# Expert gates spread over partitions by repeated DMA reads instead of selection matmuls, in a pipelined convolution and expert kernel

## The edit

The gates of a pair, 8 experts by 1024 positions, are turned once in f32 to 128 by 128, stored to DRAM (64 KB), and read back. The ring has 7 buffers of 128 by 1024 and takes nine entries a pair: the first holds the gates as 8 rows in either half of the partitions (for the bias), each of the other eight holds one expert's gates, read by two DMAs that each repeat one row of 4 KB over 64 partitions. VectorE multiplies in place with the normalized tokens, which ScalarE copies once a pair to two banks of PSUM. An expert step is now one expert and 1024 positions, in four tiles of 64 by 64. Bias and experts 0 to 3 stand in one group in TensorE's order, experts 4 to 7 in another. The router's matmuls go from four to two, since the tokens are no longer kept in two doubled copies. VectorE's order of work is unchanged.

```diff
+        gate_mem = [nc.dram_tensor(f"gate_mem{n}", (P, P), F32, kind="Internal").ap() for n in range(2)]
...
-        dup_c = [[pair_tile(10 + 2 * n + p) for p in range(2)] for n in range(2)]
+        hat1_c = pair_tile(10)
+        ring = [pair_tile(11 + n) for n in range(3)] + [sb(f"gates{n}", [P, B, P]) for n in range(RING - 3)]
...
-        z_half = [sb(f"z_half{n}", [P, HALF]) for n in range(Z_BUFS)]
+        z_half = [ring[3 + n // 2][:, 4 * (n % 2):4 * (n % 2) + 4, :].rearrange("p b s -> p (b s)") for n in range(4)]
...
+        hat1_ps = banks[:, 2:4, :].rearrange("p a n -> p (a n)")
...
+            def ring_entry(m, t, par):
+
+                q, n = t - L_EXPERT, (par - L_EXPERT) % 2
+                if not runs(q):
+                    return
+                j = ENTRIES * q + m
+                tile, rows = ring[j % RING], gate_mem[n].rearrange("(e f b) s -> e f (b s)", e=N_E, f=2)
+                wait(sp, s_ex, j - RING + 1)
+                for f in range(2):
+                    count, src = (N_E, rows[:, f, :]) if m == 0 else (C, rows[m - 1, f:f + 1].to_broadcast([C, PAIR_COLS]))
+                    sp.dma_start(tile[C * f:C * f + count, :, :].rearrange("p b s -> p (b s)"), src
+                                 ).then_inc(s_ring[j % RING], 16)
+
             def iteration(t, par):
+                q, n = t - L_GATE, (par - L_GATE) % 2
+                if runs(q):
+                    sp.wait_ge(s_gate_c, q + 1)
+                    wait(sp, s_ex, ENTRIES * (q - 1))
+                    sp.dma_start(gate_mem[n], gate_c[:, :]).then_inc(s_gate_mem, 16)
+                    sp.wait_ge(s_gate_mem, 16 * (q + 1))
+                for m in range(4):
+                    ring_entry(m, t, par)
+                q, n = t, par
+                if runs(q) and not (isinstance(q, int) and q == 0):
+                    wait(sp, s_x1, 2 * (q - 1))
+                    sp.dma_start(x_t[n][:, :, :], x_pairs[q]).then_inc(s_x_loaded[n], 16)
                 q, n = t - L_X3, (par - L_X3) % 2
                 if runs(q):
                     sp.wait_ge(s_x3, 2 * (q + 1))
@@ -360,15 +389,15 @@
                     for p in range(2):
                         sp.dma_start(kept_pairs[q][:, :, p, 0:C], x3_t[n][:, :, C * p:C * p + C]
                                      ).then_inc(s_kept_x[n], 16)
-                q, n = t, par
-                if runs(q) and not (isinstance(q, int) and q == 0):
-                    wait(sp, s_x1, 2 * (q - 1))
-                    sp.dma_start(x_t[n][:, :, :], x_pairs[q]).then_inc(s_x_loaded[n], 16)
+                for m in range(4, 7):
+                    ring_entry(m, t, par)
                 q = t - L_LOGIT
                 if runs(q):
                     sp.wait_ge(s_hat[3], q + 1)
                     for p in range(2):
                         sp.dma_start(kept_pairs[q][:, :, p, C:ROW], hat3[:, p::2, :]).then_inc(s_kept_hat, 16)
+                for m in range(7, ENTRIES):
+                    ring_entry(m, t, par)
 
             all_iterations(iteration)
...
-                by_batch = lambda ap: ap.rearrange("p (b f) e -> p b (f e)", f=2)
-                steps = 6
+                steps = 2
                 gp.wait_ge(s_share, q + 1)
                 gp.tensor_tensor(gate[:, :, :], first[:, :, :], spread_over(rs[7][:, :], N_E), ALU.mult
                                  ).then_inc(s_gp, 1)
                 gp.tensor_tensor(rest[:, :, :], second[:, :, :], spread_over(rs[8][:, :], N_E), ALU.mult
                                  ).then_inc(s_gp, 1)
                 gp.wait_ge(s_gp, steps * q + 2)
-                wait(gp, s_gate_ptr, 2 * q)
-                copies = [gate_part[:, :, n::PARTS, :] for n in range(PARTS)]
-
-                def for_copies(n, ap):
-                    return by_batch(ap[:, :, :]).unsqueeze(2).to_broadcast(copies[n].shape)
-
-                gp.tensor_tensor(copies[0], for_copies(0, gate), for_copies(0, rest), ALU.add).then_inc(s_gp, 1)
-                gp.wait_ge(s_gp, steps * q + 3)
-                gp.tensor_tensor(gate[:, :, :], gate[:, :, :], rest[:, :, :], ALU.add).then_inc(s_gp, 1)
-                gp.wait_ge(s_gp, steps * q + 4)
-                gp.tensor_tensor(by_batch(rest[:, :, :]), by_batch(gate[:, :, :]), gate_part[:, :, 0, :],
-                                 ALU.subtract).then_inc(s_gp, 1)
-                gp.tensor_tensor(copies[1], for_copies(1, gate),
-                                 gate_part[:, :, 0:1, :].to_broadcast(copies[1].shape), ALU.subtract).then_inc(s_gp, 1)
-                gp.wait_ge(s_gp, steps * q + 6)
-                gp.tensor_tensor(copies[2], for_copies(2, rest), gate_part[:, :, 1:2, :].to_broadcast(copies[2].shape),
-                                 ALU.subtract).then_inc(s_gate_part, 1)
+                wait(gp, s_gate_ptr, q)
+                by_expert = lambda ap: ap[:, :, :].rearrange("p (b f) e -> p e f b", f=2)
+                gp.tensor_tensor(gate_tok[:, :, :, :], by_expert(gate), by_expert(rest), ALU.add
+                                 ).then_inc(s_gate_tok, 1)
...
-            def dup_evac(hb, t, par):
-
-                q, n = t - L_ROUTE, (par - L_ROUTE) % 2
-                if not runs(q):
-                    return
-                free_again(act, s_z, 2 * G_STEPS, q)
+            def hat1_evac(hb, t, par):
+
+                q = t - L_ROUTE
+                if not runs(q):
+                    return
+                wait(act, s_route_mm, q)
+                wait(act, s_hat1_ps, 2 * q)
                 act.wait_ge(s_dup_tr, 2 * q + hb + 1)
-                for p in range(2):
-                    for copy in range(2):
-                        nc.scalar.activation(halves(dup_c[n][p][C * copy:C * copy + C, :, :], hb),
-                                             turn_ps[hb][C * p:C * p + C, :], ACT.Copy).then_inc(s_dup_c, 1)
+                nc.scalar.activation(halves(hat1_c, hb), turn_ps[hb], ACT.Copy).then_inc(s_dup_c, 1)
+
+            def hat1_to_psum(t, par):
+
+                q = t - L_EXPERT
+                if not runs(q):
+                    return
+                act.wait_ge(s_dup_c, 2 * (q + 1))
+                wait(act, s_z, N_E * q)
+                for hb in range(2):
+                    nc.scalar.activation(banks[:, 2 + hb, :], halves(hat1_c, hb), ACT.Copy).then_inc(s_hat1_ps, 1)
...
-                free_again(act, s_g, 2 * G_STEPS, q)
-                for hb in range(2):
-                    act.wait_ge(s_gate_ptr, 2 * q + hb + 1)
-                    nc.scalar.activation(gate_c[n][:, HALF * hb:HALF * hb + HALF],
-                                         turn_ps[hb].bitcast(BF16)[:, 0:HALF], ACT.Copy
-                                         ).then_inc(s_gate_c, 1)
+                q = t - L_GATE
+                if not runs(q):
+                    return
+                wait(act, s_gate_mem, 16 * q)
+                act.wait_ge(s_gate_ptr, q + 1)
+                nc.scalar.activation(gate_c[:, :], turn_ps[0][:, 0:P], ACT.Copy).then_inc(s_gate_c, 1)
...
             def scaled(k, t, par):
 
-                q, n = t - L_EXPERT, (par - L_EXPERT) % 2
-                if not runs(q):
-                    return
-                for p in range(2):
-                    step = 2 * G_STEPS * q + 2 * k + p
-                    dve.wait_ge(s_g, step + 1)
-                    wait(dve, s_ex, step - (Z_BUFS - 1))
-                    nc.vector.tensor_tensor(z_half[(2 * k + p) % Z_BUFS][:, :], g_ps[p], halves(dup_c[n][p], k // EPAIRS),
-                                            ALU.mult).then_inc(s_z, 1)
+                q = t - L_EXPERT
+                if not runs(q):
+                    return
+                j = ENTRIES * q + 1 + k
+                dve.wait_ge(s_hat1_ps, 2 * (q + 1))
+                dve.wait_ge(s_ring[j % RING], 16 * ring_loads(j))
+                z = ring[j % RING][:, :, :].rearrange("p b s -> p (b s)")
+                nc.vector.tensor_tensor(z, hat1_ps, z, ALU.mult).then_inc(s_z, 1)
...
-                for p in range(2):
-                    for hb in range(2):
-                        at = E2 * (2 * p + hb)
-                        last = mm(turn_ps[0][at:at + E2, :], router_sb[:, :], halves(dup_c[n][p], hb),
-                                  start=True, stop=True, tile_position=(0, at))
+                for hb in range(2):
+                    last = mm(turn_ps[0][E2 * hb:E2 * hb + E2, :], router_sb[:, :], halves(hat1_c, hb),
+                              start=True, stop=True, tile_position=(0, E2 * hb))
                 last.then_inc(s_route_mm, 1)
 
             def route_turn(t, par):
@@ -1187,57 +1183,46 @@
                 pe.wait_ge(s_route_c, q + 1)
                 take_turn(1, s_route_sb, 2 * (q + 1))
                 for i in range(4):
-                    last = turn(turn_ps[1][:, P * i:P * i + P], route_c[:, P * i:P * i + P], ident[:, :])
+                    last = turn(turn_ps[1][:, 2 * E2 * i:2 * E2 * i + 2 * E2], route_c[:, P * i:P * i + P],
```

(163 more changed lines are left out.)

40 lines of the change are left out of this document (15 added, 25 removed).

## The program it belongs to

```python
def _L0_ffn_ref(x, router_w, router_b, expert_w, expert_b):
    router_probs = jax.nn.softmax(x @ router_w + router_b, axis=-1)
    top_p, top_i = jax.lax.top_k(router_probs, K)            # K = 2 of E = 8
    top_p = top_p / jnp.sum(top_p, axis=-1, keepdims=True)
    expert_out = jnp.einsum('bnd,edc->bnec', x, expert_w) + expert_b
    gathered = jnp.take_along_axis(expert_out, top_i[..., None], axis=2)
    return jnp.einsum('bnk,bnkc->bnc', top_p, gathered)
...
x = x + _L0_conv_ref(_ln_c(x), L0_conv_W)
t = t + _L0_ffn_ref(_ln_t(t), L0_ffn_router_w, L0_ffn_router_b, L0_ffn_expert_w, L0_ffn_expert_b)
x = x + _L1_conv_ref(_ln_c(x), L1_conv_W)
t = t + _L1_ffn_ref(_ln_t(t), L1_ffn_gate_w, L1_ffn_gate_b, L1_ffn_weight1, L1_ffn_weight2)
```

## The kernel as it stood

| | |
|---|---|
| time, median of 3 (lowest, highest) | 1474.42 us (1473.08, 1474.63) |
| profiled execution: time, span | 1473.69 us, 1472.0 us |
| TensorE matmul busy | 1299.4 us (88%) |
| VectorE busy | 1178.3 us (80%) |
| GpSimd busy | 686.7 us (47%) |
| ScalarE busy | 584.1 us (40%) |
| DMA moved | 74.90 MB, mean 51 GB/s |

### Profiler output for the unedited kernel

One profiled execution on the slowest core, in us unless ns is written; L12 is line 12 of the kernel. 1 busy time (PEld: TensorE's weight loads), 2 busy tenths in 40 slices (PEclk: granted clock), 3 DMA queues, 4 the chain that ended last, 5 costly groups with the idle time before them and its releaser, 6 DMA issues.

```text
span 1472.0 us, 18607 instructions
## 1 busy us (share of the span) xinstructions
PE 1299.4 (88%) x5834; PEld 597.0 (41%) x5834; DVE 1178.3 (80%) x2620; ACT 584.1 (40%) x1118; POOL 686.7 (47%) x673
## 2 busy tenths in 40 slices
PE   2687999999999999999999999999999999885044
PEld 1333344444444444444444444444444444332023
DVE  2467788888888888888889988888888988762984
ACT  1333344444444444444444444444443454422210
POOL 1334454455455555455445545545554454332154
PEclk9899999999999999999999999999999999998557
DMA  1000112222221222222211122222212211114500
GB/s 50 15 18 17 29 43 54 58 58 58 58 58 47 54 58 58 58 58 58 58 46 47 40 56 58 58 58 58 51 50 58 58 44 43 43 45 103 116 24 15
DMA packets 208768, 74.90 MB, mean 51 GB/s; under 512 B 138493, under 2 KB 208189, under 8 KB 208669
## 3 DMA queue, kind: packets, MB, share of 16 engines
q1 hardware_dynamic: 207389, 72.10, 19.8%
q0 software_dynamic: 1024, 1.57, 0.3%
q10 hardware_dynamic: 256, 0.03, 0.0%
HBM read 22.84 MB, written 50.86 MB: 50 GB/s over the span
## 4 chain that ended last, share of the span: by engine, by line
PE 29%; issue 28%; POOL 27%; DVE 12%; ACT 3%; SPq 1%; POOLq 0%; DMA 0%; DVEq 0%; ACTq 0%
PE banks L1142 11%; PE banks L1239 8%; POOL hat_tiles L429 7%; PE banks L1116 4%; POOL hat_tiles L421 4%; POOL hat L421 4%; POOL hat L429 4%; DVE z_half L776 3%; PE banks L1228 3%; POOL gate_part L452 2%; ACT pair_tiles L559 2%; POOL gate_part L458 2%; POOL gate_part L461 1%; POOL ln_mean L413 1%; POOL rl L454 1%
## 5 line engine op out<-in xcount | busy, mean ns | idle before, releaser
L1142 PE MATMUL banks<-pair_tiles,conv_w 128*128 128x512 f32 x1260 | 618.2, 599 | 9.4 <-DVE pair_tiles L763 8.0
L776 DVE TENSOR_TENSOR z_half<-banks,pair_tiles 128x512 f32<-128x512 f32 x512 | 328.1, 683 | 80.4 <-PE banks L1228 80.2
L1142 PEld LDWEIGHTS banks<-pair_tiles,conv_w 128*128 128x128 f32 x1260 | 219.2, 192 | 184.6 <-issue 146.8
L1239 PE MATMUL banks<-z_half,expert_pair_w 128*64 128x512 f32 x1024 | 251.3, 610 | 2.1 <-DVE z_half L776 2.1
L429 POOL TENSOR_TENSOR hat<-hat,ln_rstd 128x1024 f32<-128x1024 f32 x64 | 121.7, 1902 | 213.2 <-DVE ln_rstd L744 213.2
L413 POOL TENSOR_TENSOR ln_mean<-ln_sum,one_over_c 128x16 f32<-128x16 f32 x128 | 28.3, 221 | 341.0 <-DVE ln_sum L723 341.0
L731 DVE TENSOR_REDUCE ln_var<-square 128x16 f32<-128x1024 f32 x128 | 155.2, 1213 | 19.4 <-ACT square L532 19.2
L1228 PE MATMUL banks<-gate_c,spread 128*128 128x512 bf16 x512 | 158.1, 386 | 11.5 <-DVE z_half L776 11.2
L559 ACT ACTIVATE pair_tiles<-banks 64x512 f32<-64x512 f32 x256 | 151.5, 592 | 23.4 <-PE banks L1116 14.8
L429 POOL TENSOR_TENSOR hat_tiles<-hat_tiles,ln_rstd 128x1024 f32<-128x1024 f32 x64 | 121.6, 1901 | 12.1 <-DVE ln_rstd L744 12.1
L537 ACT ACTIVATE ln_dev<-ln_var,eps 128x16 f32<-128x16 f32 x128 | 39.4, 308 | 216.2 <-DVE ln_var L731 215.4
(11 more groups left out here) (186 smaller groups left out, 1516.6 us busy)
## 6 DMA issues: line engine op xcount, KB each, us to landing
pair_tiles<-in_x SPq DMA_DIRECT2D x32, 512.0 KB, 5.1
out_x<-x_t SPq DMA_DIRECT2D x32, 512.0 KB, 3.3
kept_rows<-x_t SPq DMA_DIRECT2D x64, 256.0 KB, 4.8
kept_rows<-hat SPq DMA_DIRECT2D x64, 256.0 KB, 3.5
pair_tiles<-in_L_ffn_weight SPq DMA_DIRECT2D x1, 2080.0 KB
conv_w<-in_L_conv_W SPq DMA_DIRECT2D x4, 80.0 KB, 2.4
bias_rest<-in_L_ffn_expert_b ACTq DMA_DIRECT2D x16, 2.0 KB
conv_w<-in_L_conv_W SPq DMA_DIRECT2D x4, 64.0 KB, 2.5
```

What stands on the lines that cost most here:

```text
L776: nc.vector.tensor_tensor(z_half[(2 * k + p) % Z_BUFS][:, :], g_ps[p], halves(dup_c[n][p], k // EPAIRS), ALU.mult).then_inc(s_z, 1)
L1142: last = mm(conv_ps[l][:, :, lo:hi], conv_w[l][:, tap, :], src[:, :, lo + d:hi + d], start=(i == 0), stop=(i == len(SHIFTS) - 1))
L1239: mm(ffn_ps[hb][C * p:C * p + C, :], expert_pair_w[:, a, :], z_half[(2 * k + p) % Z_BUFS][:, :], start=False, stop=(a == EPAIRS - 1), skip ...
```

## A guess before measuring

TensorE was taken to set the pace: 39.35 us an iteration less 3.4 gives a floor of 36.0, plus 1.3 for stalls 37.3; 32 times 2.05 gains about 65 us, so 1409 us, range 1365 to 1510.

## Timing with the edit

The kernel now needs 23.7% more time.

The kernel takes 1824.33 us (median of four, 1821.19 to 1827.30) against 1474.53 us: ratio 1.237, 95% interval 1.235 to 1.240. That is 350 us more, or 10.9 us in each of the 32 iterations that carry experts.

A forecast was written before the change was run, and what follows sets the result against it.

The forecast's parts named there:

- TensorE's saving: On TensorE, 3.4 us of spread matmuls and about 0.5 of transposes removed, bias adds 0.5: net 3.4 us less an iteration.
- VectorE's load: VectorE needs 34.8 of 39.35 us an iteration; eight products of 1024 columns for sixteen of 512 save about half a microsecond.
- It fits, but not without stalls; I add 1.3 us: On the DMA engines, 16 us of reads beside 8 us already there fit an iteration; stalls add 1.3 us, giving 37.3.
- The way to the other side: Repeated reads streaming no faster than 512 KB in 3.5 us close a loop of 44 us, about 1620 us; slower 0.23.
- main sum: On the DMA engines, about 2 us of streaming for each 512 KB, so the reads fill 16 us an iteration.
- The loop through DRAM: New in each iteration: gates, store, read back, eight VectorE products, choice of experts, next gates; it reads 4 MB.

## Looking back

### Why the forecast of a gain was wrong

**The main cause.** In this kernel one DMA queue carries, in a fixed order, reads that VectorE must have and stores whose data no engine reads in the same iteration. The reads of the last two of nine ring entries stand behind a store that waits for GpSimd. Before the change the same store waited as well, 194.4 us in 400, but no engine waited for a DMA there. Now VectorE takes its last two products before it chooses experts, and TensorE needs that choice to go on. With only those two reads moved ahead of that store the kernel took 1590.6 us in place of 1824.3; with only the reads of entries 4 to 6 moved ahead of the load of x and the other stores, 1695.4 us; with both, 1560.0 us, against 1474.5 before the change. So 264 of the 350 us are the order of the queue, acting on a ring whose reads fill the DMA engines: their share is 1.05 at 235 GB/s where they are full, and with half of the bytes in the order as it was the kernel took 1669.2 us. The two are not additive terms. The first read behind the blocking store lands 7 us after its issue, since the 512 KB of the store and its own are then still to be moved; how the 234 us divide between the store's wait and these bytes no run shows.

**TensorE's saving: right as work.** The forecast took the selection matmuls off TensorE, expected four 64 by 64 tiles to cost no more than two of 128 by 64, and put the work of an iteration at 36.0 us. With the queue reordered and reads of 64 bytes, an iteration's work without waits and low clock was 35.3 us. Two expert steps took 1.77 us from start to start (922.87 to 924.64), against 1.87 us for the same work before (823.16 to 825.03). The Trainium skill says in "TensorEngine Tiling (Array Packing)", section "Tiling Modes", that different tiles can load weights and multiply in parallel; the trace agrees: sixteen instructions of 64 by 64 take 1.77 us, where four convolution instructions of the full 128 by 128 take 1.84.

**VectorE's load: right.** The forecast had the eight long products save about half a microsecond on the sixteen short ones. From start to start a long one takes 1.13 us and a pair of short ones took 1.21, so the eight save 0.6 us. VectorE was busy 262 of 400 us after the change, so its busy time was not the limit.

**"It fits, but not without stalls; I add 1.3 us": the step that failed.** The forecast compared the DMA engines' 24 us of work with an iteration's length and allowed 1.3 us for stalls above TensorE's 36.0. The measured iteration is 50.3 us (39.35 and 350 / 32), so 14.3 us stand in the place of the 1.3; about 8 of them are the order of the queue (264 / 32). The work of the DMA engines was 29 us (a share of 0.58 of 50.3 us), which still fits. But it can't spread over the iteration. The gates come at its start, seven buffers must serve nine entries, and the last reads must end before the choice. The queue waited 212.8 us in 600 for the next gates, with nothing to issue, and 110.8 us at the store ahead of the last reads. VectorE waited 129.3 us for the reads, about 10.8 us an iteration. The place of each read in the queue and what stands ahead of it was in the diff, and was not followed.

**The way to the other side: a loop, but too short and for a wrong reason.** The forecast's case for a slower kernel was a loop of 44 us and 1620 us if 512 KB took 3.5 us; in its main sum it took 2 us, an estimate without a measured read behind it. They take 2.2 us at 235 GB/s, or 2.6 us by the DMA engines' work (29.2 us, less 8.3 before, over eight reads; an estimate from the shares 0.58 and 0.21). The loop is longer all the same, 50.3 us, by the wait in the queue, by the landing times, and by TensorE's work behind the choice.

**The loop through DRAM: not the cause by itself.** With reads that wait for no gates the kernel still took 1722.1 us. Taking the round trip away left the load of x ahead of entries 4 to 6, where it waited 140.3 us in 600 for VectorE, the same store ahead of the last reads, and the ring as it was. With the queue reordered and reads of 64 bytes, where the round trip is still there, VectorE waits for its reads for under 5 us in the whole kernel. So once the queue is in order the trip without its bytes makes VectorE wait for almost nothing; reads without gates in that order were not run. Nor is it the repetition of a row: with 64 different rows the kernel took 1779.0 us.

**What was left out: idle time slows TensorE afterwards.** In an idle stretch of nine microseconds the granted clock fell from 1.00 to 0.50 of full speed, the 1.2 GHz of the two levels; it stayed there for the first four microseconds of work, and four convolution instructions took 3.54 us in place of 1.84. Over 600 to 1000 us the mean granted clock fell from 1.00 to 0.90. The Trainium skill, "TensorE: Matmul & The Clock Gate", Part 1, calls these two states a half and a full rate set by how busy TensorE has been; the trace agrees.

**The 85 us that reordering leaves.** Cutting the reads to 64 bytes takes 41 us of them; the expert steps at four places in TensorE's order, with full reads, take 27 us. Even with almost no bytes the kernel is 45 us above the one before. It saved about 4 us of TensorE's work an iteration and got it back as waits: in one iteration 4.07 us of waits and 1.7 us of low clock, in the next 5.69 us of waits at full clock, both 41.1 us long. The largest steady wait, 2.2 us for the hat tiles (the normalized rows that GpSimd makes for the first convolution), was not there before (0.2 us in 400). From the transpose that feeds VectorE and GpSimd to the one that takes their result it is 7.5 us before, in the changed kernel and in the reordered ones. Before, TensorE filled this time; the gate turn, the bias and two pairs of selection matmuls that stood in it are gone. So about half of the saving was taken out of a place where TensorE then waits. That the wait would go if other work were put there is argued, not run. Another 1.07 us is new too: the single gate turn now stands ahead of the transposes, which wait until ScalarE has copied the gates out of the same bank.

### What to carry to other kernels

Work moved from a saturated engine to the DMA engines is not free because their mean share is low: ask when the first byte can be asked for, when the last must be there, and how many buffers lie between. In one queue, put the reads that an engine will wait for ahead of every store, above all of a store that itself waits; here that order was worth 264 us with not a byte changed. Work taken off an engine is worth its time only where the engine does not then wait for a chain of the others that is as long as before. And TensorE can pay twice for a long wait, in the wait and in the slower clock behind it.

### What the runs showed of the hardware

- Reads of one 4 KB row into 64 partitions stream at about 230 GB/s with the DMA share at 0.95 to 1.04 (the second row below, a stretch of such reads); 64 different rows in their place changed the kernel's time by 2.5%.
- A lower clock can follow a wait of only 2.2 us, and need not: in the reordered queue, at 944 us, the granted clock is 1.00 ahead of such a wait and 0.57 in the four microseconds behind it. In the changed kernel it is 1.00 behind waits of 2.21 and 2.10 us (913.09 and 917.96 us), and 1.00 behind one of 2.22 us at 953.61 us in the run with reads of 64 bytes.

```profile
944.00:948.00 4.00, 4.00 (x12) 2.65 (x12) 3.96 (x6) 2.55 (x5) 2.03 (x2) 0.57 1.04 229
936.00:942.00 6.00, 5.79 (x26) 3.17 (x24) 5.42 (x10) 1.09 (x2) 2.06 (x2) 1.00 0.95 229
```

- A product on VectorE of 128 by 1024 in f32 with an operand in two banks of PSUM took 1.22 us. Of those of 512 columns before, two in a row took 1.27 to 1.29 us.
- Issuing the two stores of 256 KB in small pieces took 1.99 us before, 3.45 us with reads of 64 bytes, 5.46 us in the changed kernel and 9.20 us in the reordered queue, with seven ring entries just ahead: the four times rise with what was still to be moved ahead of these stores.
